# A two-sweep graph kernel: the radial network moves from the first sweep to the second, and the turn of the first is put in another order

### What is the reference?

```python
def layer0(x, src, dst, edge_weight, n_norm, w1, gamma1, beta1, w2, eps, gamma_h, beta_h):
    agg = segment_sum(edge_weight[:, None] * x[src], dst)
    h = relu(batchnorm((agg + eps * x) @ w1.T, gamma1, beta1))
    return relu(batchnorm((h @ w2.T) * n_norm, gamma_h, beta_h)) + x

def layer1(node_in, attr4, emb10, w_00_0, w_11_0, w_01_1, w_10_1, fc_w1, fc_w2, src, dst):
    # msg_ang: products of node_in[src] with attr4 and the four 64 x 64 weights
    h = silu(emb10 @ fc_w1 / sqrt(10.0)) * SILU_NORM       # the radial network
    msg_rad = h @ fc_w2 / sqrt(64.0)
    return segment_sum(msg_ang * msg_rad, dst) / sqrt(16.0)

x = x + layer0(relu(layernorm(x)), ..., n_norm=deg ** -0.5)    # deg: edges per destination
x = x + layer1(relu(layernorm(x)), ...)
```

### What was edited?

- The radial network (hidden product, Silu, product with `fc2`, reduction, coefficients) leaves sweep one. Sweep two computes it two superblocks ahead of use, into a `coef` of two buffers in place of one for all superblocks. Its edge data is loaded there.
- In sweep one the 16 lookups go from u = 1 to 5 to u = 0 to 3, and the 49 dense products from u = 6 to 12 to u = 4 to 11.
- The low-bit one-hots (`dense_lo`) are made four at a time for the next turn, in place of one ahead of each lookup.
- The dense sums are copied from PSUM to SBUF by ScalarE and added two at a time in the next turn (u = 4 to 11), in place of 16 additions at u = 13 to 15. Their bases are loaded one by one.
- The addition of a pair comes one step later; masks are made two superblocks ahead, in four buffers, and the edge counts one ahead.

```diff
 def sweep_one(...):
-        look_ups = {u: range(3 * u - 3, 3 * u) for u in range(1, 5)} | {5: range(12, CHUNKS)}
-        products = {u: range(7 * u - 42, 7 * u - 35) for u in range(6, 13)}
-        additions = {13: range(0, 4), 14: range(4, 10), 15: range(10, CHUNKS)}
+        look_ups = {u: range(4 * u, 4 * u + 4) for u in range(4)}
+        products = {u: range(6 * u - 24, 6 * u - 18) for u in range(4, 11)} | {11: range(42, NTILES)}
+        additions = {u: range(2 * u - 8, 2 * u - 6) for u in range(4, 12)}
+        final_additions = {1: range(0, 6), 2: range(6, 11), 3: range(11, CHUNKS)}
+        low_bits = {5 + 2 * k: range(4 * k, 4 * k + 4) for k in range(CHUNKS // 4)}
+        evict_dense, turn_at = 11, 13
...
         # tensor, step
-                pe.wait_ge(hid_sb, g + SLOTS)
-                nc.tensor.matmul(hidden, m.emb[0:J * EMB, q % 2, P * a:P * (a + 1)], m.fc1[0:J * EMB, :],
-                                 start=True, stop=True).then_inc(hid_ready, 1)
-                pe.wait_ge(sel_ready, g + 1)
...
-                pe.wait_ge(hid_sb, g + SLOTS + 1)
-                for j in range(J):
-                    last = nc.tensor.matmul(count[W * a:W * (a + 1)], m.maskb[:, b, j, :], m.ones_b[:, 0:1], ...)
...
+                pe.wait_ge(sel_ready, sb_of(r, i, u) + 2)
+                count_edges((u + 1) % SLOTS)
         # scalar, step
-                act.wait_ge(hid_ready, sb_of(r, i, u) + 1)
-                act.wait_ge(rad_sb, sb_of(r, i, u) + 1)
-                nc.scalar.activation(m.hid[:, b, :], hidden, ACT.Silu, scale=EMB ** -0.5).then_inc(hid_sb, 1)
...
+                if u == turn_at:
+                    act.wait_ge(denseT_ready, r * TURNS + i + 1)
+                    act.wait_ge(dense_added, addition_of(r, i, CHUNKS) + 1)
+                    nc.scalar.activation(m.denseT_sb[...], denseT, ACT.Copy).then_inc(dense_moved, 1)
         # vector
+            def low(i, chunks):
+                lo = m.lo[:, bass.ds(i * CHUNKS + chunks[0], len(chunks))]
+                nc.vector.tensor_tensor(m.dense_lo[:, chunks[0]:chunks[0] + len(chunks), :],
+                                        m.iota_p[:, :].unsqueeze(1).to_broadcast([P, len(chunks), P]),
+                                        lo.unsqueeze(2).to_broadcast([P, len(chunks), P]), ALU.is_equal)
...
             def look_up(r, i, c):
-                nc.vector.tensor_scalar(m.dense_lo[:, c % 2, :], m.iota_p[:, :], m.cols[:, 0, c:c + 1], None, ALU.is_equal)
...
-            def add_dense(r, i, chunks):
-                _, bases = nc.values_load_multi_w_load_instructions(
-                    m.base8_i[0:1, bass.ds(i * CHUNKS + at0, len(chunks))], engines=[mybir.EngineType.DVE], ...)
+            def add_dense(r, i, chunks, pairs_before):
+                dve.wait_ge(dense_moved, r * TURNS + i + 1)
+                dve.wait_ge(added, run_of(r, i, 2 * pairs_before) + 3)
+                bases = [dve.value_load(m.base8_i[0:1, bass.ds(i * CHUNKS + c, 1)], min_val=0, max_val=NPAD - WD) for c in chunks]
                 for c, base in zip(chunks, bases):
...
-                    nc.vector.tensor_tensor(window, window, denseT[:, :, WD * c:WD * (c + 1)], ALU.add).then_inc(dense_added, 1)
+                    nc.vector.tensor_tensor(window, window, m.denseT_sb[:, :, WD * c:WD * (c + 1)], ALU.add).then_inc(dense_added, 1)
...
-                nc.vector.tensor_tensor(hid, hid, m.fc2[:, :].unsqueeze(1).to_broadcast([P, J, HID]), ALU.mult).then_inc(weighed, 1)
-                nc.vector.tensor_reduce(m.radial[:, b, :], hid, AX.X, ALU.add).then_inc(rad_ready, 1)
-                nc.vector.tensor_tensor(m.coef[:, bass.ds(t, 1), :, :]..., m.attr[...], m.radial[...], ALU.mult).then_inc(rad_sb, 1)
...
 def sweep_two(...):
         # tensor, step: after the sums of g and ahead of its transposes
+                pe.wait_ge(hid_sb, g + ahead)
+                hide(h, (u + ahead) % SLOTS)
         # scalar, step: after the copies of the sums of g
+                act.wait_ge(hid_ready, g + ahead + 1)
+                act.wait_ge(rad_ready, g + 1)
+                silu(b)
         # vector, step: after the selection of t + 1 and ahead of the additions of g
                 select(t + 1, 1 - b, g + 1)
+                coefficients(g + ahead, b, h, (u + ahead) % SLOTS)
```

More of the change, by code:

```diff
@@ L648, in sweep_one @@
         mark_a, mark_d, mark_pe, mark_p, mark_s = m.marks
         block = ctx.enter_context(nc.Block())
-        hidden, sums = m.ps[0][:, 0:2 * P], m.ps[1][:, 0:D]
+        count, sums = m.ps[0][:, 0:1], m.ps[1][:, 0:D]
         looked_up = [m.ps[2 + b][:, 0:NTILES * WD] for b in range(2)]
-        dense, denseT = m.ps[4][:, 0:D], m.ps[4][:, D:2 * D].rearrange("p (k n) -> p k n", k=2)
-        deg, count = m.ps[5][0:HI, 0:P], m.ps[0][:, 2 * P:2 * P + 1]
+        dense, denseT = m.ps[4][:, 0:D], m.ps[4][:, D:2 * D]
@@ L660, in sb_of @@
+        products = {u: range(6 * u - 24, 6 * u - 18) for u in range(4, 11)} | {11: range(42, NTILES)}
[3 more added lines that the diff above has]
+        evict_dense, turn_at = 11, 13
+        assert 4 * 4 == CHUNKS and 6 * 7 < NTILES
+        round_additions = (TURNS + 1) * CHUNKS + 1
         def sb_of(r, i, u):
@@ L790, in turn_pair, with count_edges @@
                 last.then_inc(sumsT_ready, 2)
-            def step(r, i, u):
[L793 to L796, removed]
-                pe.wait_ge(hid_sb, g + SLOTS)
-                pe.sem_inc(mark_pe, 1)
-                nc.tensor.matmul(hidden, m.emb[0:J * EMB, q % 2, P * a:P * (a + 1)], m.fc1[0:J * EMB, :],
-                                 start=True, stop=True).then_inc(hid_ready, 1)
-                pe.wait_ge(sel_ready, g + 1)
-                pe.sem_inc(mark_pe, 1)
+            def count_edges(a):
+                for j in range(J):
+                    last = nc.tensor.matmul(count[W * a:W * (a + 1)], m.maskb[:, a, j, :], m.ones_b[:, 0:1],
+                                            start=(j == 0), stop=(j == J - 1))
+                last.then_inc(count_ready, 1)
+            def step(r, i, u):
+                q, a = u // SLOTS, u % SLOTS
                 pair = gathered(i, u) and u % 2 == 1
@@ L810, in step @@
                         multiply(r, i, products[u])
[L811 to L816 removed]
                 if pair:
                     turn_pair(r, i, u)
[L819 removed]
+                if u == turn_at and not last_turn(i):
                     turn_dense(r, i)
@@ L904, in _ @@
             dve.wait_ge(chain, 1)
-            select(0, 0, 0, 0, True)
+            select(0, 0, 0, True)
+            select(1, 1, 1, True)
+            for chunks in low_bits.values():
+                low(0, chunks)
             def look_up(r, i, c):
@@ L909, in look_up, with add_pair @@
                 dve.sem_inc(mark_d, 1)
-                nc.vector.tensor_scalar(m.dense_lo[:, c % 2, :], m.iota_p[:, :], m.cols[:, 0, c:c + 1], None, ALU.is_equal)
-                nc.vector.tensor_scalar(m.dense_sel[:, c % 2, :], m.iota_d[:, :], m.cols[:, 1, c:c + 1], m.cols[:, 2, c:c + 1],
+                nc.vector.tensor_scalar(m.dense_sel[:, c % 2, :], m.iota_d[:, :], m.cols[:, 0, c:c + 1], m.cols[:, 1, c:c + 1],
                                         ALU.is_equal, ALU.mult).then_inc(lookup_ready, 1)
-            def add_dense(r, i, chunks):
-                at0 = chunks[0]
-                _, bases = nc.values_load_multi_w_load_instructions(
-                    m.base8_i[0:1, bass.ds(i * CHUNKS + at0, len(chunks))], engines=[mybir.EngineType.DVE], min_val=0,
-                    max_val=NPAD - WD, skip_runtime_bounds_check_because="the window's base is held to this range when it is made")
+            def add_pair(r, i, u, dense_before):
+                run = run_of(r, i, u - 1)
+                t = i * MACRO + u - 1
+                dve.wait_ge(dense_added, addition_of(r, i, dense_before) + 1)
+                dve.wait_ge(sumsT_ready, run + 2)
+                dve.sem_inc(mark_d, 1)
+                bases = [dve.value_load(m.base_i[0:1, bass.ds(t + s, 1)], min_val=0, max_val=NPAD - W) for s in range(2)]
+                for s, base in enumerate(bases):
+                    dve.wait_ge(added, run + 3 + s)
+                    window = m.agg3[:, 0:2, bass.ds(base, W)]
+                    nc.vector.tensor_tensor(window, window, sumsT[u // 2 % 2][:, :, s, :], ALU.add).then_inc(added, 1)
@@ L942, in step @@
                     if not last_turn(i):
-                        for k, src in enumerate((m.lo[:, :], m.code, m.w8[:, :])):
+                        for k, src in enumerate((m.code, m.w8[:, :])):
                             nc.vector.tensor_copy(m.cols[:, k, :], src[:, bass.ds(i * CHUNKS, CHUNKS)])
@@ L949, in step @@
                     dve.sem_inc(mark_d, 1)
-                if not last_turn(i):
-                    for c in look_ups.get(u, ()):
-                        look_up(r, i, c)
                 dve.wait_ge(count_ready, g + 1)
                 dve.sem_inc(mark_d, 1)
```

(99 more changed lines are left out.)

222 lines of the change are left out of this document (108 added, 114 removed).

### What did one profiled run look like?

How to read it: one execution, slowest core, us unless ns; L and a number is a source line. 1 busy time by engine, 2 the same in 40 slices (tenths; PEclk the granted TensorE clock), 3 DMA queues, 4 the chain that set the end, 5 groups by cost and what they waited for, 6 DMA issues and landing times. The chain is left out here.

```text
span 4648.7 us, 65531 instructions
## 1 busy us (share of the span) xinstructions
PE 3300.1 (71%) x14936; PEld 2142.6 (46%) x14936; DVE 1844.5 (40%) x6062; ACT 795.3 (17%) x2101; POOL 2824.0 (61%) x2879
## 2 busy tenths in 40 slices
PE   6678778777767867867864666766666666666667
PEld 5445444444434534544433444444444444444446
DVE  7444444444444444444465222222222222222222
ACT  5221122122122122112225000000000000000000
POOL 2555455545545545545515777777777777777772
PEclk9788888878878878878875877777887777888778
DMA  5322222222222222222234333333333333333335
GB/s 187 90 77 85 72 76 80 79 70 81 83 67 77 86 66 77 85 71 77 81 107 151 104 103 102 104 102 103 102 104 103 102 104 100 104 104 104 103 103 152
DMA packets 237750, 444.56 MB, mean 96 GB/s; under 512 B 90540, under 2 KB 141808, under 8 KB 237468
## 3 DMA queue, kind: packets, MB, share of 16 engines
q0 software_dynamic: 135552, 370.33, 27.0%
q1 hardware_dynamic: 95408, 66.45, 4.9%
q10 hardware_dynamic: 6636, 6.40, 0.4%
HBM read 410.33 MB, written 32.64 MB: 95 GB/s over the span
## 5 line engine op out<-in xcount | busy, mean ns | idle before, releaser
L1070 POOL DMA_INDIRECT rows<-h_tab,idx x1612 | 1571.8, 975 | 497.0 <-issue 423.2
L730 POOL DMA_INDIRECT rows<-g_tab,idx x1212 | 1184.1, 977 | 1033.8 <-PE bank L776 693.5
L1092 PE MATMUL bank<-rows,work 128*128 128x256 f32 x3232 | 1108.1, 503 | 418.6 <-DMA rows<-h_tab,idx 413.6
L1092 PEld LDWEIGHTS bank<-rows,work 128*128 128x128 f32 x3232 | 776.5, 252 | 636.7 <-issue 501.5
L751 PE MATMUL bank<-big,work 128*128 128x256 f32 x2450 | 575.6, 386 | 0.0
L1147 DVE TENSOR_TENSOR big<-big,bank 128x32 f32 x404 | 76.2, 189 | 1213.5 <-PE bank L1100 1213.5
L741 PE MATMUL bank<-big 128*128 128x392 f32 x800 | 423.5, 659 | 171.9 <-DVE big L911 169.0
L751 PEld LDWEIGHTS bank<-big,work 128*128 128x128 f32 x2450 | 451.0, 190 | 118.3 <-issue 64.0
L1100 PE MATMUL bank<-ident,work 128*128 128x128 f32 x1616 | 289.7, 308 | 274.5 <-ACT work L1113 274.5
L1100 PEld LDWEIGHTS bank<-ident,work 128*128 128x128 f32 x1616 | 192.6, 155 | 476.9 <-issue 476.9
L1112 ACT ACTIVATE work<-bank 128x64 f32<-128x64 f32 x404 | 90.5, 224 | 1875.5 <-PE bank L1092 1875.5
(11 more groups left out here) (172 smaller groups left out, 2575.7 us busy)
## 6 DMA issues: line engine op xcount, KB each, us to landing
rows<-h_tab,idx POOLq DMA_INDIRECT x1612, 2.7
rows<-g_tab,idx POOLq DMA_INDIRECT x1212
big<-in_emb_rows SPq DMA_DIRECT2D x101, 80.0 KB
xh_tab<-rows SPq DMA_DIRECT2D x25, 256.0 KB, 2.2
g_tab<-big SPq DMA_DIRECT2D x25, 256.0 KB, 2.4
big<-xh_tab SPq DMA_DIRECT2D x5, 1280.0 KB, 14.4
x_tab<-rows SPq DMA_DIRECT2D x25, 256.0 KB, 2.2
h_tab<-rows SPq DMA_DIRECT2D x25, 256.0 KB, 2.2
```

What stands on the lines that cost most here:

```text
L730: pool.indirect_dma_start(out=m.rows[:, a, j, :], out_offset=None, in_=m.g_tab, in_offset=bass.IndirectOffsetOnAxis(ap=m.idx[:, q, J * a + ...
L1070: pool.indirect_dma_start(out=m.rows[:, a, j, :], out_offset=None, in_=m.h2_tab, in_offset=bass.IndirectOffsetOnAxis(ap=m.idx[:, q, J * a ...
L1092: last = nc.tensor.matmul(sums[b], m.sel[:, b, j, :, :].rearrange("p c n -> p (c n)"), m.rows[:, a, j, :], start=(j == 0), stop=(j == J - 1))
```

### How long did it take before?

| what | value |
|---|---|
| time, median of 3 runs | 4639.1 us (4635.75 to 4640.86) |
| the profiled execution | 4650.68 us, span 4648.7 us |
| busy over the span | PE 3300.1 us (71%), DVE 1844.5 (40%), ACT 795.3 (17%), POOL 2824.0 (61%) |
| stretch 300 to 1350 us (sweep one) | PE 795.35, DVE 502.71, ACT 214.72, POOL 551.95 us busy of 1050; granted TensorE clock 0.82 |
| stretch 2800 to 3600 us (sweep two) | PE 542.88, DVE 219.00, ACT 77.81, POOL 609.51 us busy of 800; granted clock 0.78 |

### What happened to the run time?

The kernel now needs 8.8% less time.

The kernel after takes 4228.68 us (median of 4 runs, 4226.85 to 4234.45) beside 4639.4 us before; the ratio is 0.9118, 95% interval 0.9102 to 0.9134. That is 410.7 us less; 4115 us was forecast.

What follows compares the result with a forecast made beforehand. Sweep one was taken as bound by three coupled engines near 60 us, 67 us a turn, sweep two by the gathers; 4639 - 550 + 25 = 4114 us, predicted as 4115 us, with 4010 to 4290 us 8 times in 10.

Steps and rivals of the forecast that it cites:

- main mechanism: Sweep one: TensorE loses the hidden product, 12.9 us a turn, VectorE the radial product and followers, about 20 us a turn.
- The gathers' wait is what can be won: Sweep one: GpSimd waits 28.8 us of each 88.8 us turn for TensorE's sums; that wait is what the change can win.
- Most of the lookups' wait for VectorE goes: Sweep one: most of the 155.8 us that lookups wait for VectorE goes, as low-bit one-hots are ready a turn ahead.
- VectorE at 63 us a turn, three engines near 60, 67 us for the turn: Sweep one: VectorE about 63 us, TensorE about 58, gathers about 60; coupled by semaphores, the turn takes 67 us.
- Single loads of bases for 17 us a turn, from 2.1 us a pair: Sweep one, VectorE's dense additions: sixteen single base loads cost about 17 us a turn, where batched ones cost 3.2 us.
- 25.25 turns at the saving of one: Sweep one: a gain of 21.8 us a turn over 25.25 turns gives 550 us.
- Sweep two stays at the gathers' pace, 25 us more: Sweep two: gathers set the pace, hidden product falls mostly inside TensorE's waits; 25 us added for longer landings and setup.
- The other side: Sweep two: radial work in series with the sums, 2.4 us on each of 404 superblocks, about 970 us; slower: 0.06.

### Why was the prediction right, and which sizes were off?

The forecast was 4115 us with a range of 4010 to 4290; measured were 4228.7 us. Direction and main mechanism held; three terms of the sum were mis-sized, and one wait that should have gone grew.

**The main cause.** Sweep one shortened by 465.3 us (from 2217.9 to 1752.6), because TensorE and VectorE, which hand each other work in every superblock, both lost work in it, so that the sums come sooner and free the gathers' slots: the gathers' wait for sums fell from 28.8 to 8.7 us a turn. Moving the radial network alone, with the old order of the turn, took the kernel from 4639 to 4360.9 us; the new order took the remaining 132 us. The parts of the move gain far less than the whole: leaving out VectorE's radial product and reduction alone shortened a turn by 0.3 us, leaving out the hidden product and the Silu alone by 3.4 us, the whole network by 13.7 us. The reading that each engine's part was hidden behind the other's fits the waits: with VectorE's part out, VectorE stood 306.1 us for the lookups' banks in place of 188.6. It is not all of it, as TensorE's granted clock fell in that run (0.79 in place of 0.82) and its products took longer. No run left out exactly these two parts together: the whole network's 13.7 us also hold the coefficients, the edge loads and the waits between the engines.

**The gathers' wait is what can be won.** Right. The forecast took 28.8 us of wait in a turn of 88.8 as the ceiling; 20.1 of them went, and the turn is now 69.5 us.

**Most of the lookups' wait for VectorE goes.** Wrong. The low-bit one-hots are ready a turn ahead, but the wait went from 169.0 to 194.8 us over the lookup products of the whole kernel. VectorE starts the turn late: in the turn from 1038.3 to 1107.8 us of the kernel after, the first lookup waits 4.28 us for it.

**VectorE at 63 us a turn, three engines near 60, 67 us for the turn.** The step that missed is the allowance for the coupling: 4 us were added to the busiest engine. In the turn from 1038.3 to 1107.8 us VectorE was busy 26.6 us, spent 23.2 us before its additions (loads and range checks of bases) and 2.8 us at the turn's start (the loop's branch), and stood 11.0 us for TensorE; 5.9 us are small gaps. That is 58.5 us of its own, less than the 63 forecast, and 11.0 us of coupling in place of 4. TensorE was busy 52.1 us of the turn. The turn is 2.5 us longer than forecast, 63 us over 25.25 turns. What holds it is VectorE's chain: with the bases of two additions loaded by one batched load, and their range checks left out, the turn fell to 65.6 us and the kernel to 4117.5 us, while half of TensorE's dense products left out changed next to nothing (69.8 us, 4235.8 us).

**Single loads of bases for 17 us a turn, from 2.1 us a pair.** Right in kind, too high in size: the dense additions have 1.55 us of issue for two loads, 12.4 us a turn. Over a third of it is not loading: a load takes 0.30 us, and the range check that each single load brings ends 0.28 us after it, 0.56 us for two. The batched loads of the kernel before had no such check.

**25.25 turns at the saving of one.** Counted 550 us; 19.3 us a turn times 25.25 (404 superblocks by 16) are 487, and sweep one lost 465.3 us. The 24 periods between the 25 turns gave 462.0 us (2130.9 less 1668.9), and all that lies before the first and behind the last only 3.3. That is 22 us of the miss.

**Sweep two stays at the gathers' pace, 25 us more.** The pace stayed the gathers', and TensorE took the hidden product in the time in which it had waited for ScalarE: that wait (212.7 us in 1600 before) is gone. The groups of the kernel after, stretch 2400 to 4000 us:

```profile
L1128 PE MATMUL bank<-rows,work 128*128 128x256 f32 x2440 | 817.5, 494 | 357.2 <-DMA rows<-h_tab,idx 355.1 <-issue 1.1
...
L1108 PE MATMUL bank<-scratch 40*128 40x256 f32 x610 | 238.0, 474 | 0.0
...
L1143 PE MATMUL bank<-ident,work 128*128 128x128 f32 x1220 | 206.8, 295 | 12.5
```

But sweep two grew by 51.7 us, twice the forecast, and not by longer landings: the issue time before the gathers stayed (423.2 and 429.1 us), while the gathers themselves went from 975 to 1007 ns, 32 ns over 1612 of them. The timeline of the kernel after shows when (POOL the gathers, L1193 the product with `fc2`, L1185 the product with the coefficients):

```profile
2602.06 0.96 POOL L1097 DMA_INDIRECT rows<-h_tab,idx  x1 [0.30 <-PE bank L1128]
...
2603.17 0.42 DVE L1193 TENSOR_TENSOR scratch<-scratch,fc 128x256 f32<-128x256 f32 x1 [2.24 <-ACT scratch L1154]
2603.33 1.10 POOL L1097 DMA_INDIRECT rows<-h_tab,idx  x1 [0.31 <-issue]
...
2605.71 0.69 DVE L1185 TENSOR_TENSOR work<-work,scratch 128x512 f32<-128x512 f32 x1 [0.18 <-DVE work L1179]
2605.99 1.25 POOL L1097 DMA_INDIRECT rows<-h_tab,idx  x1 [0.31 <-issue]
```

A gather that starts while one of these products runs takes 1.10 or 1.25 us here, the other 0.96. With the product with `fc2` (L1193) left out of sweep two, and the edge loads kept, the gathers fell to 984 ns and the sweep by 36.9 us. The rest, to 975 ns, is the product with the coefficients, which both kernels have: 81 of 1328 gathers started while it ran before, 214 of 1373 with the product with `fc2` left out. Of the 114 us between forecast and measurement, 63 us come from the turn's length, 22 us from the count of turns and 27 us from sweep two, together 112.

**The other side.** A series of hidden product, Silu and coefficients on every superblock of sweep two, for 5060 us, didn't come: made two superblocks ahead, they hide in the gathers' time.

### What carries over to other kernels?

When two engines pass work back and forth in every step, price a removal by what leaves both at once; here either engine's share alone gave a quarter of it or less, and TensorE's granted clock fell in both runs (0.79 and 0.80, where it was 0.82). After such a step, look for time that no row shows: the "issue" before small additions was register loads and range checks, 23 us of a 69.5 us turn. Loading two bases at once and without their checks gave 111 us, and in the trace about three quarters of the time saved before a dense addition are the checks. Work moved into a stage that is bound by gathers is cheap (51.7 us here, where sweep one lost 330.9 by the move alone), but count what it does to the gathers themselves.

### What did the runs show of the hardware?

- Large VectorE products lengthen the gathers that start while they run. Worked out from the trace of the kernel after between 2400 and 3200 us: 330 gathers that started while no VectorE instruction ran took 0.957 us on average, with 0.974 the longest. 105 that started during L1185 (a product of 512 elements, both inputs in SBUF) took 1.176 us, and 81 during L1193 (256 elements, both in SBUF) 1.043 us. 43 that started during the reduction took 0.959 us, and 11 during the small product of 16 elements 0.956 us. The Trainium skill, in "SBUF — State Buffer", section "Who interferes with whom", says that a VectorE instruction with two SBUF inputs contends with a GpSimd instruction that reads SBUF, and that a reduction never does on this chip. The gathers read their indices from SBUF, and the rows of the two large products and of the reduction agree; the small product has two SBUF inputs too, and its 11 gathers show nothing of it.
- The spans of GpSimd are called unreliable in the Trainium skill ("Perfetto Trace Analysis", section "GPSIMD Engine Instruction"), which advises the spacing of starts. Here both agree: starts are 1.26 us apart around a gather of 0.96 us (2608.80 and 2610.06) and 1.40 to 1.55 us apart around those of 1.10 and 1.25 us.
- The step from one turn of the loop to the next cost VectorE 2.8 us: its branch is at 1035.42 us, and the next instruction starts at 1038.22.
- Two single register loads with a range check each cost VectorE 1.55 to 1.8 us of issue, one load of two without checks about 0.9 us. A single load took 0.30 us and its check ended 0.28 us after it; a load of two took 0.54 us.
- TensorE's granted clock, a mean over its two levels (1.2 and 2.4 GHz) in each stretch, followed its own work. In the turn from 1038.3 to 1107.8 us of the kernel after it was 0.94, nearly all at the upper level, in the 29 us in which TensorE was 95% busy, and 0.71 in the last 12.8 us, at 25%. In 300 to 1100 us it was 0.88 after, 0.80 with half of the dense products left out and 0.91 with batched bases; the mean 128x392 lookup product took 656 ns before and 596 ns after. So leaving out TensorE's work gave back less than its rows. Leaving out work of VectorE cost TensorE clock as well: with VectorE's radial product and reduction out of the kernel before, it was 0.79 in place of 0.82 in 300 to 2300 us, and TensorE was busy 1603.2 us in place of 1510.8.
